# Gathers of a graph network that skip the edges outside their block of nodes

## What was changed

In setup, two operations add 2 x 12544 to the source index of every edge outside its step's block, so that the index lies beyond the table of 12544 rows. Each gather of the edge passes gets a bound of 12543, with rows beyond it skipped without an error. A skipped row leaves its place in the ring as it was, so each pass first clears its ring, and GpSimd waits for that before its first gather.

```diff
@@ setup, VectorE
                 link(dve.tensor_scalar(dead[:, :, :], inblk[:, :, :], -1.0, BIG, ALU.add, ALU.mult))
+                link(dve.tensor_scalar(inblk[:, :, :], inblk[:, :, :], -1.0, -float(2 * NP), ALU.add, ALU.mult))
+                link(dve.tensor_tensor(sf[:, :, :], sf[:, :, :], inblk[:, :, :], ALU.add))
@@ sage_edges
             def _(pool):
+                pool.wait_ge(ring_clear, 1)
                 with pool.Fori(0, NC_ // SRCB) as g:
...
                                 pool.indirect_dma_start(
                                     msg[:, (b % 2) * CH + j, 0:D], None, table,
-                                    bass.IndirectOffsetOnAxis(ap=src[:, b, j:j + 1], axis=0)).then_inc(gathered[(b % 2) * KG + k], 16)
+                                    bass.IndirectOffsetOnAxis(ap=src[:, b, j:j + 1], axis=0),
+                                    bounds_check=NP - 1, oob_is_err=False).then_inc(gathered[(b % 2) * KG + k], 16)
...
+                dve.memset(msg[:, :, 0:D], 0.0).then_inc(ring_clear, 1)
                 dve.memset(msg[:, :, D:MW], 1.0).then_inc(ones_set, 1)
@@ conv_edges
             def _(pool):
+                pool.wait_ge(ring_clear, 1)
                 with pool.Fori(0, PAIRS) as g:
...
                                 pool.indirect_dma_start(
                                     kv[:, h * CH + j, :], None, t.kv_d,
-                                    bass.IndirectOffsetOnAxis(ap=src[:, h, j:j + 1], axis=0)).then_inc(gathered[h * KG + k], 16)
+                                    bass.IndirectOffsetOnAxis(ap=src[:, h, j:j + 1], axis=0),
+                                    bounds_check=NP - 1, oob_is_err=False).then_inc(gathered[h * KG + k], 16)
...
+                dve.memset(kv[:, :, :], 0.0).then_inc(ring_clear, 1)
                 link(dve.memset(t.acc[:, :], 0.0))
```

More of the change, by code:

```diff
@@ L504, in sage_edges @@
         ps = psum("ps_sums", [P, 4, 512])
-        ones_set, sums_set, rel_in, blk_in, go_v, go_p = (
-            sem(k) for k in ("ones_set", "sums_set", "rel_in", "blk_in", "go_v", "go_p"))
+        ring_clear, ones_set, sums_set, rel_in, blk_in, go_v, go_p = (
+            sem(k) for k in ("ring_clear", "ones_set", "sums_set", "rel_in", "blk_in", "go_v", "go_p"))
         src_in = [sem(f"src_in{b}") for b in range(SRCB)]
@@ L1093, in conv_edges @@
         gathered = [sem(f"gathered{k}") for k in range(2 * KG)]
-        go_v, go_p, go_t, chain_v = (sem(k) for k in ("go_v", "go_p", "go_t", "chain_v"))
+        ring_clear, go_v, go_p, go_t, chain_v = (sem(k) for k in ("ring_clear", "go_v", "go_p", "go_t", "chain_v"))
         scored, rec_used, blk_used, away_ready = (sem(k) for k in ("scored", "rec_used", "blk_used", "away_ready"))
```

## The program it belongs to

```python
def _sage_layer(h, edge_src, edge_dst, W, b, inv_deg):
    msgs = h[edge_src]
    agg = jax.ops.segment_sum(msgs, edge_dst, num_segments=h.shape[0]) * inv_deg
    return jnp.concatenate([h, agg], axis=1) @ W + b

def _transformer_conv(h, src, tgt, edge_attr, ...):
    q, k, v = ...                       # (n, 4, 32) each
    e = (edge_attr @ We).reshape(-1, HEADS, C)
    alpha = jnp.einsum('ehc,ehc->eh', q[tgt], k[src] + e) / jnp.sqrt(jnp.float32(C))
    amax = jax.ops.segment_max(alpha, tgt, num_segments=n)
    ex = jnp.exp(alpha - amax[tgt])
    a = ex / jax.ops.segment_sum(ex, tgt, num_segments=n)[tgt]
    out = jax.ops.segment_sum((v[src] + e) * a[..., None], tgt, num_segments=n)
    ...

h = jnp.maximum(_layernorm(x), 0.0)
x = x + _L0_gnn_ref(h, src, dst, ...)   # two SAGE layers
h = jnp.maximum(_layernorm(x), 0.0)
x = x + _L1_gnn_ref(h, ...)             # two attention layers
```

## The kernel as it stood

| | us |
|---|---|
| median of three runs (lowest to highest) | 9841.44 (9828.97 to 9850.21) |
| the profiled execution | 9832.39 |
| its span in the trace | 9830.6 |
| GpSimd busy | 6505.4 (66%) |
| VectorE busy | 5603.4 (57%) |
| TensorE busy, matmul | 5378.6 (55%) |
| ScalarE busy | 2975.9 (30%) |
| attention gathers (3328), busy / idle before them | 3273.5 / 1696.6 |
| SAGE gathers, first pass (1664), busy / idle before them | 1584.9 / 559.2 |
| SAGE gathers, second pass (1664), busy / idle before them | 1584.7 / 750.9 |

### Profiler output for the unedited kernel

The page is one execution under the profiler, slowest core; times in us unless marked ns, Lnnn a source line. Parts: engine busy times, 40 slices in busy tenths (PEclk is TensorE's granted clock), DMA queues, the critical chain, the costliest instruction groups (busy, mean ns, idle before and its releaser), DMA issues. The chain is left out here.

```text
span 9830.6 us, 135707 instructions
## 1 busy us (share of the span) xinstructions
PE 5378.6 (55%) x24088; PEld 4487.0 (46%) x24088; DVE 5603.4 (57%) x17532; ACT 2975.9 (30%) x6690; POOL 6505.4 (66%) x6729
## 2 busy tenths in 40 slices
PE   1444444447444444443367777777656777767775
PEld 1333333335333333332246666666525666656663
DVE  4333333332333333334777777777767777777776
ACT  2000000002000000000256666666525666666663
POOL 4777777771577777775067777777606777777770
PEclk8555555558655555555777777777787777777777
DMA  5222222222222222222355555555435555555553
GB/s 118 52 53 52 53 53 53 52 53 76 61 53 52 53 53 53 53 53 56 120 160 161 159 159 160 161 160 161 135 129 161 157 159 156 156 159 159 159 149 105
DMA packets 648320, 1053.31 MB, mean 107 GB/s; under 512 B 287942, under 2 KB 445894, under 8 KB 621528
## 3 DMA queue, kind: packets, MB, share of 16 engines
q0 software_dynamic: 268320, 659.00, 24.2%
q1 hardware_dynamic: 286552, 323.24, 10.4%
q10 hardware_dynamic: 93408, 70.66, 2.2%
HBM read 974.79 MB, written 77.54 MB: 107 GB/s over the span
## 5 line engine op out<-in xcount | busy, mean ns | idle before, releaser
L1138 POOL DMA_INDIRECT conv_kv<-key_value,conv_src x3328 | 3273.5, 984 | 1696.6 <-issue 973.2
L537 POOL DMA_INDIRECT second_msg<-sage_hidden_projected,second_src x1664 | 1584.7, 952 | 750.9 <-issue 506.5
L537 POOL DMA_INDIRECT first_msg<-sage_in,first_src x1664 | 1584.9, 952 | 559.2 <-issue 506.8
L1394 PE MATMUL conv_ps_sums<-conv_pv,conv_sel 128*128 128x136 f32 x6656 | 1501.6, 383 | 441.5 <-DVE conv_pv L1197 255.8
L594 PE MATMUL first_ps_sums<-first_msg,first_sel 128*128 128x129 f32 x3328 | 857.4, 438 | 1257.9 <-DVE first_sel L548 903.2
L594 PE MATMUL second_ps_sums<-second_msg,second_sel 128*128 128x129 f32 x3328 | 857.1, 438 | 1249.2 <-DVE second_sel L548 905.9
L1394 PEld LDWEIGHTS conv_ps_sums<-conv_pv,conv_sel 128*128 128x128 f32 x6656 | 1248.1, 268 | 628.3 <-DVE sums L1224 320.2
L1375 PE MATMUL conv_ps_query<-query_table,conv_selT 128*128 x6656 | 1339.9, 364 | 75.1 <-issue 61.6
L594 PEld LDWEIGHTS first_ps_sums<-first_msg,first_sel 128*128 128x128 f32 x3328 | 744.2, 329 | 1371.0 <-DVE first_sel L548 988.2
L594 PEld LDWEIGHTS second_ps_sums<-second_msg,second_sel 128*128 128x128 f32 x3328 | 744.1, 328 | 1362.3 <-DVE second_sel L548 987.6
L1375 PEld LDWEIGHTS conv_ps_query<-query_table,conv_selT 128*128 128x128 f32 x6656 | 1182.6, 263 | 96.4 <-issue 78.6
(11 more groups left out here) (210 smaller groups left out, 5448.4 us busy)
## 6 DMA issues: line engine op xcount, KB each, us to landing
conv_place<-place_rows SPq DMA_DIRECT2D x208, 1024.0 KB
conv_kv<-key_value,conv_src POOLq DMA_INDIRECT x3328
first_msg<-sage_in,first_src POOLq DMA_INDIRECT x1664
second_msg<-sage_hidden_projected,second_src POOLq DMA_INDIRECT x1664
key_value<-project_kv ACTq DMA_DIRECT2D x28, 896.0 KB
conv_pen<-run_penalties SPq DMA_DIRECT2D x832, 24.2 KB
project_hT<-conv_in_transposed SPq DMA_DIRECT2D x28, 448.0 KB
combine_hT<-conv_in_transposed SPq DMA_DIRECT2D x28, 448.0 KB
```

Source lines behind the costliest of these rows:

```text
L537: pool.indirect_dma_start(msg[:, (b % 2) * CH + j, 0:D], None, table, bass.IndirectOffsetOnAxis(ap=src[:, b, j:j + 1], axis=0)).then_inc(g ...
L1138: pool.indirect_dma_start(kv[:, h * CH + j, :], None, t.kv_d, bass.IndirectOffsetOnAxis(ap=src[:, h, j:j + 1], axis=0)).then_inc(gathered[ ...
L1394: last = pe.matmul(sums_of(step), sel[:, h * CH + step, :], pv[:, step, :, :].rearrange("p h w -> p (h w)"), start=True, stop=True)
```

## Expected

The prediction took GpSimd's gathers to bound the edge passes. With a free test and no saving from skips, 9841 us plus about 18 us of fixed additions gave 9860 us; it took 9865 us, range 9640 to 10250 us.

## Timing with the edit

The edit cost 4.2% of the run time.

| | before, us | after, us |
|---|---|---|
| median, both measured on one chip (8 runs each) | 9832.75 | 10250.15 |
| ratio, 95% interval | | 1.042 [1.0409, 1.0432] |
| span in the trace | 9830.6 | 10252.8 |
| GpSimd busy | 6505.4 | 6898.3 |
| software queue | 659.00 MB, 24.2% | 621.06 MB, 22.0% |

The account below looks back on a forecast made before the run.

Parts of the forecast that it names:

- What sets the pace: Edge passes: GpSimd's gathers pace them, 1.27 us apart in a SAGE pass; one takes 0.944 us whatever bytes it moves.
- No gather disappears: Edge passes: no instruction goes away, only some rows inside gathers, about 5.8% of the slots; the gather runs 6656 times.
- The strongest way to a faster kernel: Edge passes: gather time follows live rows, 55 ns less each, 365 us in all, about 9495 us; faster had chance 0.30.
- a test that costs nothing: Gathers: checking each index is free and skips save nothing, so only about 18 us are added, giving 9860 us.
- second case: Gathers: the index test or an extra bound-setting instruction costs 0.05 us each, adding 333 us, about 10190 us.
- the fixed additions: Setup and pass starts: two VectorE operations 2.9 us, attention ring clears 13.7, SAGE ring clears 1.7, about 18 us together.
- An extra instruction that sets the bound: Before each gather: a possible added instruction, priced with the index test as alternatives at 0.05 us per gather, 333 us.

## Looking back

### Why the prediction was right in its direction and wrong in its size

The change made the kernel 4.2% slower, 9832.75 to 10250.15 us. The main cause is the bound: a gather that is given one takes 997 ns instead of 944, whether its rows are skipped or not. With the bound alone, no index beyond it and no ring cleared, the kernel took 4.05% longer, and with everything but the bound 0.23%, its gathers at 947 ns. Which part of a gather takes the 53 ns stays open.

The sum from the two traces: median +53 ns in the SAGE passes and +52 in attention, 3328 of each, 349 us; more and longer collisions with VectorE, 44 us (the time by which long gathers, those over 60 ns above their pass's median, exceed it: 197.7 us after less 154.0 before); the stages around the passes, 29 us. Together 422, the growth of the span.

- **What sets the pace: right.** The prediction said that GpSimd's gathers set it and the bytes don't. After the change they still run back to back with 0.3 us before each, and 38 MB less through the software queue gave nothing back: the gathers got longer by all of what the passes lost. Two of its readings were loose, without effect on its sum: the first attention pass takes 2127.8 us and not the 2220 us of the window read, and in a SAGE pass TensorE and VectorE idle about 60% of the time, not half.
- **No gather disappears: right.** 6656 gathers before and after. The strongest way to a faster kernel, that a gather's time follows its live rows, did not happen: 996.2 ns with no row skipped and 996.5 with 97 to 128, in the first SAGE pass.
- **The number took the bound to be free: wrong, and this is the step that failed.** The prediction put 9860 us on a test that costs nothing and took 9865 as its number; the test costs 53 ns on each of 6656 gathers. The prediction had the right size in its second case, 0.05 us and 333 us, for about 10190, and did not choose it. No row before the change could price a bounded gather, since all 6721 gathers of that kernel have none; so the 0.05 was a guess, and that it came near 0.053 is luck. The range ended at 10250 and the median lies 0.15 us beyond, in effect at its edge, which is luck too. The direction is in part luck as well: the prediction gave slower a chance of 0.45 because of the fixed additions, which turned out to be 29 of the 422 us, and most of the slowdown came from the term that its number put at nothing.
- **"An extra instruction that sets the bound": there, but free.** A register write (MOVE) of 29 ns stands before each gather, and the gap there stays 0.3 us. With the bound in a register written once a pass the MOVE was gone and the kernel took 1.0427 times the time before, no less than the change.
- **A missing term: collisions with VectorE.** A gather that begins while VectorE runs an operation with both inputs in SBUF is in most cases held up by it, by 0.1 to 0.5 us. A pass whose gathers come at another pace meets these operations at other moments: in the SAGE passes the long gathers rose from 52 and 54 to 113 and 172 (+78 us), in attention their excess fell by 34 us. It is the pace that does this and not the clears: with the bound alone there were 105 and 163, with everything but the bound 55 and 55. With one operand of VectorE's selection (the comparison that builds the selection matrix) in PSUM there were none in the SAGE passes, and the ratio went from 1.042 to 1.032.
- **The fixed additions: right in kind, short in size.** 18 us were forecast, 29 measured by the traces. The operations themselves were as forecast (1.03 + 1.89 in setup, 3.47 and 6.88 us for the clears), but the first gather came 6.3 us later, not 3.8, and the stages before the attention passes grew by 9.7 and 11.9 us, not 6.9 each. Part of the rest is idle time behind each clear, which the sum had left out: 1.2 us from its end to the first SAGE gather, and 2.7 us from its end to the clear of the sums in the first attention pass.

The Trainium skill, "DMA: Bandwidth & Descriptors", section "SWDGE vs HWDGE vs iDMA", says that for a DMA issued from GpSimd its cores run software that computes the descriptors. The trace agrees with a cost of that kind: the length is paid per gather, 0.944 us for rows of 512 B and of 1024 B nearly alike, and grows with an option of the instruction, not with the rows that it moves; a skipped row still has its place in a packet, with 4 bytes.

### What to carry to other kernels

When gathers run back to back on GpSimd, ask first for the length of one instruction and for their number; skipping rows inside a gather takes bytes off queues that had room and leaves both as they were. An option that adds 50 ns to such an instruction is multiplied by its count: price it with a kernel that has the option alone before building what needs it. And when the pacing engine's step changes, count again how often it collides with its neighbours; here that was a tenth of the loss, and moving one operand to PSUM won back a quarter of the whole. In the kernel before, long gathers cost the SAGE passes only 30 us in all, so an estimate of what the same edit could win there is 30 us; it was not run.

### What the runs showed of the hardware

- A bound lengthens a gather of 128 rows from 944 to 997 ns when rows beyond it are skipped, and to 1013 ns when they would be an error (one run, without such a row); the number of rows skipped makes no difference.
- A skipped row leaves 4 of its 512 or 1024 bytes in its packet (659.00 to 621.06 MB, for 12,416 rows in each of four passes), and no packet goes away: 268320 in both.
- When a `tensor_tensor` of VectorE with both inputs in SBUF has run for over about 45 ns and a gather begins, the gather is longer by the time for which that operation still runs, less 0.13 us. Means by groups of about 100 ns, for the long gathers (over 60 ns above the median) and VectorE's selection in the SAGE passes of the kernel before and of the change; the few in the groups below are left out:

```
selection still runs, ns after the gather's start (mean)    365   436   550   |  365   456   550   622
gather longer than the median by, ns                        237   308   422   |  236   327   421   493
                                                            before            |  after
```

The stretch is the overlap less 127 to 129 ns in each column. Each of the 391 long gathers of the SAGE passes in the two traces began while a selection ran. The other way round, of the 424 that began with over 190 ns of a selection left, 391 were long. In the other 33 the selection had begun at most 44 ns before the gather, and it was the selection that grew, from 693 ns to between 723 and 767, while the gather kept its length. Such a pair in the trace after:

```profile
1509.58 0.76 DVE L552 TENSOR_TENSOR first_sel<-iota_row,first_rel 128x512 f32<-128x512 f32 x1 [2.59 <-issue]
1509.61 1.00 POOL L540 DMA_INDIRECT first_msg<-sage_in,first_src  x1 [0.31 <-issue]
```

With one input in PSUM no gather was long, and no selection took over 693 ns. In attention, all 337 long gathers of the change began during a VectorE operation with both inputs in SBUF: 314 during the product at L1205, 14 during the scan at L1294 and 9 during the two operations at L1331 and L1337. None of the 239 that began with over 190 ns left of the product at L1170, which reads one input from PSUM, was long, and none of the 501 during the sum at L1176, which has one input.

The Trainium skill, "SBUF — State Buffer", section "Who interferes with whom", says that "a DVE instruction with two SBUF inputs contends with a GpSimd instruction that reads SBUF", and that with at most one such input, outside the modes that take both ports, it does not. The runs agree on both sides, if the gather's reading of its indices from SBUF is what is held up, which no trace shows: in the SAGE passes 285 long gathers with two such inputs, none with one.
